# Cross-attention on one core: a new table of slots, with Newton steps on GpSimd and two buffers for keys and queries

**Profile.** The page is one execution under the profiler, slowest core; times in us unless marked ns, Lnnn a source line. Parts: engine busy times, 40 slices in busy tenths (PEclk is TensorE's granted clock), DMA queues, the critical chain, the costliest instruction groups (busy, mean ns, idle before and its releaser), DMA issues.

```text
span 981.8 us, 14243 instructions
## 1 busy us (share of the span) xinstructions
PE 875.9 (89%) x5612; PEld 593.5 (60%) x5612; DVE 596.5 (61%) x1343; ACT 421.1 (43%) x705; POOL 120.9 (12%) x105
## 2 busy tenths in 40 slices
PE   3588989898989898787589899999999999999997
PEld 2245555555555555554368667777677777777776
DVE  3656566758576757564298336565656556564655
ACT  1237565757575757665245123222222223222221
POOL 1202020202020100000152102011111111010200
PEclk9778999999989999999589999999999999999999
DMA  5300000000000000000210431040303031313002
GB/s 161 121 28 1 27 1 28 2 1 28 1 29 1 1 1 1 1 1 1 93 44 9 98 92 43 5 100 9 97 17 97 17 78 36 71 43 70 1 12 75
DMA packets 20900, 37.86 MB, mean 39 GB/s; under 512 B 3965, under 2 KB 14845, under 8 KB 19805
## 3 DMA queue, kind: packets, MB, share of 16 engines
q1 hardware_dynamic: 20684, 35.85, 13.6%
q10 hardware_dynamic: 144, 1.05, 0.3%
HBM read 33.48 MB, written 3.41 MB: 38 GB/s over the span
## 4 chain that ended last, share of the span: by engine, by line
PE 44%; DVE 5%; ACT 1%; DMA 1%; issue 0%; SPq 0%; DVEq 0%
PE psum L1707 14%; PE psum L1766 10%; PE psum L1698 4%; PE psum L1746 3%; PE psum L1737 3%; PE psum L1739 3%; PE psum L1721 2%; PE psum L1680 2%; PE psum L1665 1%; PE psum L1690 1%; DVE xhi L1992 1%; DMA SHW<-in_sh_up_gateT 1%; DVE shh L2051 0%; DVE left L2011 0%; DVE top L2007 0%
## 5 line engine op out<-in xcount | busy, mean ns | idle before, releaser
L1093 ACT ACTIVATE s_PT<-psum 128x1024 f32<-128x1024 f32 x128 | 131.1, 1024 | 70.0 <-PE psum L937 69.6
L1271 DVE TENSOR_REDUCE s_mx<-psum 128x2 f32<-128x514 f32 x128 | 88.0, 688 | 27.2 <-PE psum L951 26.2
L2120 DVE SCALAR_TENSOR_TENSOR x<-psum,sums,x 128x256 f32<-128x256 f32 x128 | 56.1, 479 | 68.3 <-PE psum L1766 67.3
L1272 DVE TENSOR_REDUCE s_mx<-psum 128x2 f32<-128x510 f32 x128 | 86.9, 679 | 0.0
L1893 ACT ACTIVATE sg<-psum 128x512 f32<-128x512 f32 x32 | 19.1, 598 | 154.8 <-PE psum L1739 154.8
L951 PE MATMUL psum<-s_KT,s_QX 49*128 49x512 f32 x256 | 66.5, 516 | 20.3 <-DVE s_mx L1272 19.1
L1029 PE MATMUL psum<-s_PT,s_Vx 128*17 128x256 f32 x1280 | 79.2, 395 | 1.1 <-ACT s_PT L1093 1.1
L1008 PE MATMUL psum<-wkv,s_ctxT 128*128 128x512 f32 x160 | 79.1, 630 | 0.0
L1707 PE MATMUL psum<-xhi,W1hi 128*128 128x512 f32 x192 | 66.5, 427 | 0.0
L951 PEld LDWEIGHTS psum<-s_KT,s_QX 49*128 49x128 f32 x256 | 24.6, 188 | 67.7 <-DVE s_mx L1272 42.4
L1911 ACT ACTIVATE awhi<-aw 128x512 fp32r<-128x512 f32 x32 | 20.2, 632 | 97.2 <-DVE aw L2091 97.2
(11 more groups left out here) (209 smaller groups left out, 1656.4 us busy)
## 6 DMA issues: line engine op xcount, KB each, us to landing
WB<-w_dram SPq DMA_DIRECT2D x14, 512.0 KB
s_ctxT<-in_ctxT SPq DMA_DIRECT2D x8, 640.0 KB, 3.9
W<-in_w1T SPq DMA_DIRECT2D x8, 512.0 KB, 3.6
DW<-in_downT SPq DMA_DIRECT2D x8, 256.0 KB, 9.7
out<-x SPq DMA_DIRECT2D x8, 256.0 KB, 2.1
x<-in_x SPq DMA_DIRECT2D x1, 1536.0 KB, 10.9
WT<-wp_dram SPq DMA_DIRECT2D x14, 96.0 KB
wkv<-in_wkvT ACTq DMA_DIRECT2D x1, 1024.0 KB
```

Source lines behind the costliest of these rows:

```text
L1093: act.activation(PT[:, u % 8, :, :, :].rearrange("p a k n -> p (a k n)"), pair(1), ACT.Exp).then_inc(s_free, 1)
L1271: dve.tensor_reduce(mx[:, qt, 2 * hp:2 * hp + 2, 0:1], s_[:, :, 0:IMG], AX, ALU.max)
L1272: dve.tensor_reduce(mx[:, qt, 2 * hp:2 * hp + 2, 1:2], s_[:, :, IMG:NT * P], AX, ALU.max).then_inc(m_free, 1)
L2120: ins = dve.scalar_tensor_tensor(x1[:, t, :], y_bank(n, half)[:, (i % 2) * D:(i % 2 + 1) * D], sums[:, t, f:f + 1], x1[:, t, :], ALU.mult, ...
```

**Old kernel.**

| | us |
|---|---|
| median of 3 runs | 983.78 |
| lowest and highest run | 983.02, 986.12 |
| profiled execution | 983.57 |
| its span | 981.8 |
| PE busy in the span | 875.9 (89%) |
| DVE busy | 596.5 (61%) |
| ACT busy | 421.1 (43%) |
| POOL busy | 120.9 (12%) |

**Task.**

```python
q = rms_norm(x @ Wq + bq, gq).reshape(b, -1, n, d)
k = rms_norm(ctx_txt @ Wk + bk, gk).reshape(b, -1, n, d)
v = (ctx_txt @ Wv + bv).reshape(b, -1, n, d)
k_img = rms_norm(ctx_img @ Wk_img + bk_img, gk_img).reshape(b, -1, n, d)
v_img = (ctx_img @ Wv_img + bv_img).reshape(b, -1, n, d)
img_x = _attend(q, k_img, v_img)
k_mask = jnp.arange(k.shape[1])[None, :] < context_lens[:, None]
txt_x = _attend(q, k, v, k_mask)
out = (txt_x + img_x).reshape(b, -1, n * d)
return out @ Wo + bo
```

```python
x = x + _L0_xattn_ref(_layernorm(x, axis=-1), ctx_2048, ...)
x = x + _L0_ffn_ref(_layernorm(x, axis=-1), ...)
```

**Modification.** The table of slots is new, and `WHEN_FIRST` gives other slots to some work of batch 0. The division by the sums has a row of its own (`div`), and so have the copies of the high halves (`high_q`, `high_k`), the two for the keys in two slots. The three Newton steps move from VectorE to GpSimd, where each is four operations in place of three; VectorE makes the seed. Queries and keys each get two buffers, so that batch b+1 no longer waits for batch b's halves. The first layer norm of a batch is issued six slots ahead in place of one. The statistics of the later batches are computed at the first key tile of batch 1 and at slots 8, 12 and 15, no longer at the third key tile and the keys' scaling of batch 0 and at slot 2. On ScalarE the sums of a slot are copied ahead of the keys' halves.

```diff
 
 PERIOD = HEADS
 WHEN = dict(
-    xn=(-26,), q=(-22,), kv=(-20, -18, -16, -14), rms=(-13, -12), prime_q=(-10,), prime_k=(-9, -8),
-    kt=(-3, -2, 1, 2, 4, 6, 8, 9), qt1=(-3, 1, 4, 8), max=range(16), minus=(4, 8, 12, 16), qt2=(5, 9, 13, 17),
-    score=range(7, 23), pv=(11, 15, 19, 23), o=(12, 16, 20, 24), ot=(13, 17, 21, 25), att=(26,), wo=(28,), ln2=(30, 31))
-FIRST, LAST = WHEN["xn"][0] - 1, PERIOD * (B - 1) + WHEN["wo"][0] + 1
+    xn=(-26,), q=(-24,), kv=(-22, -18, -16, -14), rms=(-12,), prime_q=(-10, -9), high_q=(-6,), prime_k=(-8, -7, -5, -5),
+    high_k=(-4, -3), kt=(-1, 0, 1, 4, 5, 6, 9, 11), qt1=(-3, 3, 4, 7), max=range(16), minus=(4, 8, 12, 16),
+    qt2=(5, 9, 13, 17), score=range(7, 23), pv=(11, 15, 19, 23), o=(12, 16, 20, 24), ot=(13, 17, 21, 25),
+    div=(15, 19, 23, 26), att=(27,), wo=(28,), ln2=(32, 33))
+WHEN_FIRST = dict(kv=(-22, -20, -18, -16), rms=(-15,), prime_q=(-14, -14), high_q=(-10,), prime_k=(-13, -13, -13, -13),
+                  high_k=(-10, -10))
+NORM_AHEAD = 6
+FIRST, LAST = WHEN["xn"][0] - NORM_AHEAD, PERIOD * (B - 1) + WHEN["wo"][0] + 1
 T_ORDER = ("qt2", "kt", "qt1", "xn", "q", "kv")
 T_BANKS, O_BANK, OT_BANK = (4, 5), 6, 7
-STATS = 2
+STATS = (8, 12, 15)
 BLOCK = 64
 ONES, IMAGE, TEXT = 48, 49, 51
 M_ROWS, S_ROWS = 49, 53
...
 def due(slot, what):
 
     for b in range(B):
-        for i, at in enumerate(WHEN[what]):
+        for i, at in enumerate(WHEN_FIRST.get(what, WHEN[what]) if b == 0 else WHEN[what]):
             if slot == PERIOD * b + at:
                 yield b, i
 
...
-        xn, xnT, q, kf = sb("xn", [P, QT, D]), sb("xnT", [P, 2, SQ]), sb("q", [P, QT, D]), sb("kf", [P, NT, D])
+        xn, xnT = sb("xn", [P, QT, D]), sb("xnT", [P, 2, SQ])
+        q, kf = [sb(f"q_{j}", [P, QT, D]) for j in range(2)], [sb(f"kf_{j}", [P, NT, D]) for j in range(2)]

...
                     xs = x1[:, b * QT:(b + 1) * QT, :]
                     pool.tensor_tensor(xs, xs, spread(bo2[:], 1, QT), ALU.add).then_inc(bo_done, 1)
 
+                def rms(b):
+                    pool.wait_ge(rms_seed, b + 1)
+                    for _ in range(3):
+                        cp.link(pool.tensor_tensor(tmp[:], ms[:], rs[:], ALU.mult))
+                        cp.link(pool.tensor_tensor(tmp[:], tmp[:], rs[:], ALU.mult))
+                        cp.link(pool.tensor_scalar(tmp[:], tmp[:], -0.5, 1.5, ALU.mult, ALU.add))
+                        cp.link(pool.tensor_tensor(rs[:], tmp[:], rs[:], ALU.mult))
+                    pool.tensor_scalar(rs[:, 0:QT], rs[:, 0:QT], float(HD) ** -0.5, None, ALU.mult).then_inc(rms_done, 1)
+
                 def low_queries(b):
                     Q = Qtok[b % 2]
                     pool.wait_ge(hiq_done, 2 * b + 1)
-                    pool.tensor_tensor(Q[:, :, :, 16:32], heads(q[:]), Q[:, :, :, 0:16], ALU.subtract).then_inc(qtok_done, 1)
+                    pool.tensor_tensor(Q[:, :, :, 16:32], heads(q[b % 2][:]), Q[:, :, :, 0:16], ALU.subtract).then_inc(qtok_done, 1)
 
                 def low_keys(b):
                     K = Ktok[b % 2]
                     pool.wait_ge(hik_done, 2 * b + 1)
-                    pool.tensor_tensor(K[:, :, :, 32:48], heads(kf[:]), K[:, :, :, 0:16], ALU.subtract).then_inc(ktok_done, 1)
+                    pool.tensor_tensor(K[:, :, :, 32:48], heads(kf[b % 2][:]), K[:, :, :, 0:16], ALU.subtract).then_inc(ktok_done, 1)
 
                 for t in Ktok + Qtok:
                     pool.memset(t[:, :, :, 48:64], 0.0).then_inc(zeroed, 1)
                 for slot in range(FIRST, LAST):
-                    for b, _ in due(slot + 1, "xn"):
+                    for b, _ in due(slot + NORM_AHEAD, "xn"):
                         norm(b)
-                    for b, k in due(slot + 1, "kv"):
-                        if k == 0 and b:
+                    for b, _ in due(slot, "rms"):
+                        rms(b)
+                    for b, _ in due(slot, "high_q"):
+                        low_queries(b)
+                    for b, i in due(slot, "high_k"):
+                        if i == 0:
+                            low_keys(b)
                             add_bias(b)
-                    for b, _ in due(slot, "prime_q"):
-                        low_queries(b)
-                    for b, i in due(slot, "prime_k"):
-                        if i:
-                            low_keys(b)
-                            if b == 0:
-                                add_bias(b)
 
             @block.tensor
             def _(pe):
...
-                def high_keys(b):
+                def high_keys(b, i):
-                    for lo in (0, 16):
-                        act.activation(Ktok[b % 2][:, :, :, lo:lo + 16].bitcast(F32R), heads(kf[:]), ACT.Copy).then_inc(hik_done, 1)
+                    act.activation(Ktok[b % 2][:, :, :, 16 * i:16 * i + 16].bitcast(F32R), heads(kf[b % 2][:]), ACT.Copy
+                                   ).then_inc(hik_done, 1)
...
                         squares_of_queries(b)
                     for b, k in due(slot, "kv"):
                         keys_and_values(b, k)
-                    for b, _ in due(slot, "prime_q"):
+                    for b, _ in due(slot, "high_q"):
                         high_queries(b)
-                    for b, i in due(slot, "prime_k"):
-                        if i:
-                            high_keys(b)
                     for b, gr in due(slot, "o"):
                         copy_sums(b, gr)
+                    for b, i in due(slot, "high_k"):
+                        high_keys(b, i)
                     for b, _ in due(slot, "att"):
                         copy_out(b)
 
...
 
                 def bias_queries(b):
                     o = see(dve, "q", b)
-                    if b:
-                        dve.wait_ge(qtok_done, b)
-                        dve.wait_ge(hiq_done, 2 * b)
-                    else:
+                    if b >= 2:
+                        dve.wait_ge(qtok_done, b - 1)
+                        dve.wait_ge(hiq_done, 2 * b - 2)
+                    elif b == 0:
                         dve.wait_ge(g["q_in"], 48)
-                    dve.tensor_tensor(q[:], o.rearrange("p (t n) -> p t n", t=QT), spread(g["bq"][:], 1, QT), ALU.add
+                    dve.tensor_tensor(q[b % 2][:], o.rearrange("p (t n) -> p t n", t=QT), spread(g["bq"][:], 1, QT), ALU.add
                                       ).then_inc(freed("q", b), 1)
 
                 def bias_keys(b, k):
                     o = see(dve, "kv", b, k)
-                    if b and k == 0:
-                        dve.wait_ge(ktok_done, b)
-                        dve.wait_ge(hik_done, 2 * b)
-                    elif k == 0:
+                    if b >= 2 and k == 0:
+                        dve.wait_ge(ktok_done, b - 1)
+                        dve.wait_ge(hik_done, 2 * b - 2)
+                    elif b == k == 0:
                         dve.wait_ge(g["kv_in"], 80)
-                    dve.tensor_tensor(kf[:, k, :], o[:, 0:D], g["bkv"][:, kind[k], 0:D], ALU.add).then_inc(kb_done, 1)
-
-                def newton():
-                    c.link(dve.scalar_tensor_tensor(tmp[:], ms[:], -0.5, rs[:], ALU.mult, ALU.mult))
-                    c.link(dve.tensor_tensor(tmp[:], tmp[:], rs[:], ALU.mult))
-                    c.link(dve.scalar_tensor_tensor(rs[:], tmp[:], 1.5, rs[:], ALU.add, ALU.mult))
-
-                def rms_first(b):
+                    dve.tensor_tensor(kf[b % 2][:, k, :], o[:, 0:D], g["bkv"][:, kind[k], 0:D], ALU.add).then_inc(kb_done, 1)
+
+                def rms_start(b):
                     dve.wait_ge(acc, 6 * b + 6)
                     vi, yi = ms[:].bitcast(I32), rs[:].bitcast(I32)
                     c.link(dve.tensor_scalar(ms[:], ms[:], 1.0 / D, EPS_RMS, ALU.mult, ALU.add))
                     c.link(dve.tensor_scalar(yi, vi, 1, None, ALU.logical_shift_right))
-                    c.link(dve.tensor_scalar(yi, yi, -1.0, float(MAGIC), ALU.mult, ALU.add))
-                    newton()
-
-                def rms_last(b):
-                    newton()
-                    newton()
-                    dve.tensor_scalar(rs[:, 0:QT], rs[:, 0:QT], float(HD) ** -0.5, None, ALU.mult).then_inc(rms_done, 1)
-
-                def prime_queries(b):
+                    dve.tensor_scalar(yi, yi, -1.0, float(MAGIC), ALU.mult, ALU.add).then_inc(rms_seed, 1)
+
+                def prime_queries(b, i):
                     dve.wait_ge(rms_done, b + 1)
                     if b == 0:
                         dve.wait_ge(g["g_in"], 80)
-                    for i in range(QT):
-                        ins = dve.scalar_tensor_tensor(q[:, i, :], q[:, i, :], rs[:, i:i + 1], g["gq"][:], ALU.mult, ALU.mult)
-                    ins.then_inc(q_ready, 1)
-
-                def prime_keys(b, ks):
-                    for k in ks:
-                        ins = dve.scalar_tensor_tensor(kf[:, k, :], kf[:, k, :], rs[:, QT + k:QT + k + 1], g["gk"][:, kind[k], :],
```

(65 more changed lines are left out.)

**Predicted.** The prediction took TensorE, executing its slots in order, to pace the attention: 983.8 - 7 (start) - 17 (banks and copied sums) - 3 (maxima) = about 957 us, range 945 to 970; faster 0.93, same 0.03, slower 0.04.

**After the run.** The kernel now needs 4.3% less time.

The changed kernel took 941.73 us (median of 4 runs, 941.63 to 945.55) against 984.12 us before: a ratio of 0.9571, with a 95% interval of 0.9527 to 0.9614.

The account below looks back on a forecast made before the run.

Parts of the forecast that it names:

- the first two, 27 us: Attention: net 7 us from the start, 17 us from two kinds of TensorE waits, 3 us from the maxima.
- The earlier start: Batch 0: statistics moved behind it free VectorE before the first keys; net gain about 7 us after Newton's move to GpSimd.
- The stand at the load of x: VectorE, batch 0: 6.44 us waiting for x, then 2.06 us of statistics; about 7 of the 8.5 us go.
- the estimated 4.5 us: Start: thirteen small Newton operations on GpSimd, with semaphores, against 2.0 us for ten on VectorE.
- The pauses: Steady state of attention: TensorE's waits shrink, 17 us at banks and copied sums plus 3 us at maxima.
- The waits at the two banks and for the copied sums: Steady state: TensorE's waits of 16.0 us for ScalarE's copies and 10.0 us for sums; 17 us expected back.
- The waits for maxima: Steady state: TensorE waits 19.1 us; 3 us expected back, with Newton out of VectorE's path.
- Each idle piece adds directly to the time: Attention: TensorE executes its slots in order and sets the pace, so each idle piece lengthens the time directly.
- The feared overrun of GpSimd: At 1 us per small operation, thirteen overrun two slots by about 7 us per batch, VectorE stalls; about 1010 us.

**Why the prediction was right in its direction and too small.**

The main cause of the outcome, 984.1 to 941.7 us: TensorE, which paces the attention, pauses less (20.9 us less waiting), starts its main work 7.6 us earlier, and, since the pauses of 1.5 to 1.6 us in the steady state are gone, runs less of its work at half clock (14.6 us less busy time for the same 5612 matmuls). The forecast had the first two, 27 us, and not the third.

- **The earlier start, forecast as 7 us, was right.** The first product for the maxima moved from 54.45 to 46.90 us. With the statistics alone put back to their old places it came at 54.54 us and the kernel took 953.0 us, so it was the statistics on VectorE that held the start, and not the table's exceptions for batch 0. The stand at the load of x was most of it: without it the bias of the fourth key tile came 6.9 us earlier. The three Newton steps took 3.7 us on GpSimd against 2.0 us on VectorE, less than the estimated 4.5 us.
- **The pauses, forecast as 20 us, came to 20.9 us, in part by luck.** TensorE's waits between the first maxima and the last output projection fell from 54.2 to 33.3 us. With the table set so that three turned tiles meet in two slots of every batch, and nothing else changed, the wait for the turned queries came back at 14.5 us and the kernel took 964.8 us, 23.1 us more than the changed kernel: the largest single part. But the terms were off, and their errors made up for each other. The waits at the two banks and for the copied sums were to give 17 us and gave 20.6 (16.0 to nothing, 10.0 to 5.4). The waits for maxima were to give 3 us and gave none in sum (19.1 to 19.5 us): between 100 and 350 us they fell from 5.5 to 1.2 us, and the statistics that now stand in slot 12 of batch 0 gave some back (one wait of 2.9 us).
- **Why the sums were copied in time is not shown.** The forecast had it from ScalarE copying the sums ahead of the keys' halves. With the halves in one slot of the new table and ahead of the sums the kernel took 941.1 us, the same, so that order costs nothing there. Before, the halves (2.01 us) stood ahead of the sums in slot 8; the new table took them out of that slot, and no run put them back.
- **The step that failed is the one that counted an idle piece once.** "Each idle piece adds directly to the time", with the projections and products "unchanged", left out what TensorE's clock does behind a pause. Before, the granted clock between 100 and 350 us was 0.95, with six stretches of half clock, 1.2 GHz in place of 2.4, of 3 to 7 us; each began within about 2 us behind a pause of 1.5 to 1.6 us. After, the clock in this stretch is 1.00. Behind one such pause the four projections of a key tile took 2.94 us, and 1.88 us with the pause filled. Shown by filling: the kernel before with 17.6 us of unneeded turns of the identity put into these pauses ran at 1.00 from 100 to 350 us and took 974.0 us in place of 984.0. More work on TensorE made it 10 us faster. The Trainium skill's page "TensorE: Matmul & The Clock Gate", section "A second HAM failure mode: psum-queue depth-cycling", tells of a kernel whose small idle gaps between groups of matmuls, as it cycles through banks of PSUM, made the clock swing between its two levels; this trace agrees, with the clock at 0.50 behind two pauses at the two banks and behind four at the copied sums.
- **Not every pause costs the clock.** Before, there were ten pauses of 1.5 to 1.6 us between 100 and 350 us, and four had no half clock behind them. The longer waits before 100 us were not filled, so the 4.3 us of half clock that went there are not shown to come of pauses.
- **What Newton's move gave over the old table is not shown.** It entered the sum with the 3 us of waits for maxima. With the Newton steps back on VectorE in the new table, all three in one slot, the kernel took 957.1 us, 15.4 us more: once a batch TensorE paused 1.49 us for the maxima, and more of the first 100 us ran at half clock. The old table had these steps in two slots, where the waits between 100 and 350 us were no longer than 0.5 us, so the 15.4 us are the price of the lump in the new table and not the gain over the old one. The parts undone one by one (23.1, 15.4 and 11.3 us, for the turned tiles, Newton and the statistics) add up to 49.8 us by the medians, and to 46.5 us by the ratios to before, more than the 42.4 us of the whole: they aren't separate shares of it.
- **The feared overrun of GpSimd** (1 us for each of its thirteen small operations, about 1010 us in all) did not come: 0.20 us each.

What stays open: which part of the new table shortened the wait for the copied sums. It matters, as four of the six low stretches, about 8.5 of the 11.8 us lost there at half clock, lay behind such waits. The second buffers, the layer norm issued six slots ahead and the division's own row were not undone alone. Before, none of VectorE's waits between 46 and 430 us ended with a copy of halves, so the single buffers did not hold it up in the old table; in the new one the next batch's first keys get their bias two slots ahead of the copies of this batch's halves, which takes a second buffer.

**What to carry to other kernels.**

Where TensorE sets the pace, read its granted clock beside its waits: a pause may be paid twice, once as idle time and again as work at half clock behind it. Spread the turns so that no slot asks for more PSUM banks than there are; one row of a table was worth 23 us here. Keep waits for late loads, and chains of small operations in one piece, off the engine whose next result TensorE needs.

**What the runs showed of the hardware.**

- Pauses of about 1.6 us were followed by half clock only some of the time: in the kernel before, six of ten between 100 and 350 us. With three turned tiles in a slot again, three of the six pauses of 1.63 us between 100 and 360 us were followed by some 3 to 7 us at 0.50, and three by none; with Newton back on VectorE, five pauses of 1.49 us between 100 and 350 us were followed by none, and yet in the changed kernel one of 1.14 us at 366 us was. So the length of a single pause doesn't tell; what decides it was not tried.
- On GpSimd an operation of 128x6 elements took 0.20 us, against 0.17 us on VectorE (1342 ns for 128x512 on GpSimd). In a chain of such operations, each waiting for the one before, they started 0.28 us apart on GpSimd and 0.20 us apart on VectorE.
